# ScalarE's small copies of a macro step: between its two exps, or behind both

**Profiler page.** One profiled execution on the slowest core, in us unless ns is written; L12 is line 12 of the kernel. 1 busy time (PEld: TensorE's weight loads), 2 busy tenths in 40 slices (PEclk: granted clock), 3 DMA queues, 4 the chain that ended last, 5 costly groups with the idle time before them and its releaser, 6 DMA issues.

```text
span 1422.8 us, 33598 instructions
## 1 busy us (share of the span) xinstructions
PE 1246.7 (88%) x12768; PEld 748.5 (53%) x12768; DVE 998.8 (70%) x2282; ACT 859.8 (60%) x1460; POOL 572.9 (40%) x576
## 2 busy tenths in 40 slices
PE   2689999999998999999999999998999999179991
PEld 1235555555555555555555555555555556157871
DVE  5967777777777767777777777777777782524443
ACT  2227777666766667667666666676667668035440
POOL 5133444433643254336433643364336403524441
PEclk9759999999999999999999999999999999579996
DMA  4436676656666556566656665666666652312215
GB/s 106 50 48 81 84 88 85 85 76 80 92 82 78 71 79 87 74 81 88 88 74 78 89 88 73 86 84 85 77 80 93 84 66 103 85 46 56 59 54 148
DMA packets 94528, 114.26 MB, mean 80 GB/s; under 512 B 38388, under 2 KB 63604, under 8 KB 94242
## 3 DMA queue, kind: packets, MB, share of 16 engines
q1 hardware_dynamic: 88962, 103.96, 52.5%
q0 software_dynamic: 5408, 8.15, 2.5%
HBM read 25.57 MB, written 10.30 MB: 25 GB/s over the span
## 4 chain that ended last, share of the span: by engine, by line
PE 74%; DVE 10%; issue 6%; ACT 4%; DMA 2%; POOL 2%; SPq 1%; ACTq 0%; POOLq 0%; DVEq 0%
PE ps L1391 20%; PE ps L1276 18%; PE ps L1377 17%; DVE maxes L910 5%; PE ps L1443 4%; PE ps L1265 4%; PE ps L1254 4%; PE ps L1454 2%; ACT probs L762 2%; POOL sorted_rows L565 2%; PE ps L1463 1%; SPq L529 1%; DMA xs<-in_x 1%; DMA expert_out<-v_ones,t_dest 1%; DVE xn L877 1%
## 5 line engine op out<-in xcount | busy, mean ns | idle before, releaser
L910 DVE TENSOR_REDUCE maxes<-ps 128x1 f32<-128x482 f32 (+3 forms) x1248 | 754.5, 650 | 200.9 <-PE ps L1276 194.7
L762 ACT ACTIVATE probs<-ps 128x800 f32<-128x800 f32 (+1 forms) x768 | 612.6, 839 | 203.7 <-PE ps L1377 200.0
L1276 PE MATMUL ps<-k_hi,q_block 128*128 128x482 bf16 (+3 forms) x1248 | 412.8, 382 | 47.3 <-ACT o_norm L723 28.8
L1377 PE MATMUL ps<-q_stack,k_stack 98*128 98x200 bf16 (+1 forms) x3072 | 359.7, 251 | 4.1 <-issue 3.4
L1391 PE MATMUL ps<-probs,v_ones 128*32 128x200 f32 x6144 | 343.5, 340 | 4.3 <-issue 4.3
L1377 PEld LDWEIGHTS ps<-q_stack,k_stack 98*128 98x128 bf16 (+1 forms) x3072 | 269.4, 101 | 97.7 <-issue 47.5
L589 POOL TENSOR_TENSOR k_mid<-k_full,k_hi 128x361 bf16<-128x361 f32 x128 | 112.2, 877 | 506.8 <-ACT k_hi L682 496.5
L1391 PEld LDWEIGHTS ps<-probs,v_ones 128*32 128x32 f32 x6144 | 161.0, 109 | 151.7 <-issue 77.3
L1276 PEld LDWEIGHTS ps<-k_hi,q_block 128*128 128x128 bf16 (+1 forms) x1248 | 110.1, 99 | 204.1 <-DVE maxes L910 81.9
L594 POOL TENSOR_TENSOR k_lo<-k_rest,k_mid 128x361 bf16<-128x361 f32 x128 | 112.9, 882 | 10.0
L673 ACT ACTIVATE k_full<-ps 128x361 f32<-128x361 f32 (+1 forms) x88 | 50.9, 607 | 104.2 <-PE ps L1254 80.5
(11 more groups left out here) (143 smaller groups left out, 833.9 us busy)
## 6 DMA issues: line engine op xcount, KB each, us to landing
k_stack<-k_hi SPq DMA_DIRECT2D x96, 361.0 KB, 8.7
k_stack<-k_mid SPq DMA_DIRECT2D x64, 361.0 KB, 14.6
ctx<-in_ctx_t SPq DMA_DIRECT2D x64, 180.5 KB, 3.4
k_stack<-k_lo SPq DMA_DIRECT2D x32, 361.0 KB, 17.5
q_stack<-q_part SPq DMA_DIRECT2D x384, 12.5 KB
v_ones<-sorted_rows SPq DMA_DIRECT2D x57, 65.0 KB
k_stack<-expert_out SPq DMA_DIRECT2D x16, 200.0 KB
k_stack<-in_w_t SPq DMA_DIRECT2D x1, 2816.0 KB, 10.5
```

Source lines behind the costliest of these rows:

```text
L762: act.activation(probs[0:r, u % 4, :].rearrange("p (a n) -> p a n", a=2), ps[0:r, 2 * (u % 2):2 * (u % 2) + 2, 0:CT], ACT.Exp).then_inc(ex ...
L910: dve.tensor_reduce(maxes[0:r, b % 2, t, c:c + 1], ps[0:r, BANKS["s", b, n][0], 0:CH[c]], AX.X, ALU.max).then_inc(sm_taken, 1)
L1276: pe.matmul(ps[0:r, BANKS["s", b, n][0], 0:CH[c]], rows, k_hi[:, b % 2, CO[c]:CO[c] + CH[c]], start=True, stop=True).then_inc(sm_made, 1)
L1377: mm = pe.matmul(ps[0:r, 2 * (u % 2) + n // 2, (n % 2) * PW:(n % 2 + 1) * PW], k_stack[0:KROWS, i % 2, hp, at_:at_ + r], q_stack[0:KROWS, ...
```

**Old kernel.**

| | before |
|---|---|
| median of 3 runs | 1421.04 us (1418.22 to 1421.8) |
| the profiled execution's own time | 1424.66 us |
| span of the profiled execution | 1422.8 us |
| TensorE busy | 1246.7 us, 88% |
| VectorE busy | 998.8 us, 70% |
| ScalarE busy | 859.8 us, 60% |
| GpSimd busy | 572.9 us, 40% |
| mean granted clock of TensorE | 0.954 |
| chain that ended last | PE 74%, DVE 10%, issue 6%, ACT 4% |

**Reference program.**

```python
x = x + tanh(g_xattn) * xattn(layernorm(x), ctx)      # x (32, 100, 128), ctx (32, 1444, 64)
#   Q = x Wq^T;  K, V = split(ctx Wkv^T);  softmax(Q K^T / sqrt(8)) V, per head;  then Wo
x = x + tanh(g_ffn) * ffn(layernorm(x))
#   mixed = h wqkv^T -> q, k, v of 8 each;  logits = softmax(q k^T) v;  the two best experts
#   out = sum over the two of score * ((silu(a) * g) w2_e^T),  (a, g) = split(h w1_e^T)
```

**Patch.** ScalarE's loop ran exp, (late high parts of the keys), exp, and then all copies of positions "a", "b" and "c". Now the copies of position "a" (turned heads, turned norm, mixed rows) stand between the two exps, behind the late high parts. Those of "b" and "c" stay behind the second exp. The order of every other engine is as before. At position "a" the plan also lists score products "s", for which ScalarE does nothing.

```diff
             late = []
+
+            def take(kind, b, n):
+                if kind == "k":
+                    take_k(b, n)
+                    late.append((b, n))
+                elif kind == "v":
+                    take_v(b, n)
+                elif kind == "z":
+                    take_heads(b)
+                elif kind == "n":
+                    take_turned(b)
+                elif kind == "r":
+                    take_mixed(b)
+                elif kind == "c":
+                    take_spots(b)
+
             for i in range(B):
                 for m in range(KT):
                     exps(i, 2 * m)
-                    for b, c in late:
-                        high_k(b, c)
-                    late = []
+                    while late:
+                        high_k(*late.pop(0))
+                    for use in PLAN.get((i, m, "a"), ()):
+                        take(*use)
                     exps(i, 2 * m + 1)
                     if m == 0 and i >= 1:
                         copy_o(i - 1)
-                    for pos in "abc":
-                        for kind, b, n in PLAN.get((i, m, pos), ()):
-                            if kind == "k":
-                                take_k(b, n)
...
-                            elif kind == "c":
-                                take_spots(b)
+                    for pos in "bc":
+                        for use in PLAN.get((i, m, pos), ()):
+                            take(*use)
```

**Forecast.** TensorE, busy for 88% of the span, was taken to bound the kernel. Turned heads (15.5 us) and turned norm (4.4 us) summed to 20 us, from 1421.0 to about 1401 us; predicted 1402 us, range 1396 to 1412 us.

**Outcome.** Faster: a run takes 1.3% less time than it did.

The kernel after the change takes 1403.55 us (median, 1397.75 to 1406.16), against 1421.42 us for the kernel before beside it (1418.22 to 1422.28). The ratio is 0.9873, with a 95% interval of 0.9838 to 0.9907: faster by 1.3%, 17.9 us.

What follows compares the result with a forecast made beforehand.

Steps and rivals of the forecast that it cites:

- The main cause: Macro step 2: TensorE idles 0.96 us for ScalarE's copy of the turned heads; 0.5 us an element, 31 times, 15.5 us.
- the sum: Whole kernel: 15.5 us for turned heads plus 4.4 us for the turned norm, stated as 20 us.
- an idle stretch of TensorE, which works in order, counts in full: Any macro step: TensorE's idle time counts in full unless a later wait takes it back.
- VectorE's maximum caps the gain at 0.5 us an element: Macro step 2: copy 0.66 us earlier, but VectorE had idled only 0.54 us before the maximum; 0.5 us counted.
- The turned norm: Turned norm's copy: one exp (0.84 us) leaves the way, against VectorE idle of 0.58 us; 0.55 us, 8 times, 4.4 us.
- The second exp, late by a small copy: ScalarE's second exp starts 0.26 us later, but its results are wanted only a macro step later.
- The mixed rows: Copies of the mixed rows: they have no wait in the list and give nothing.
- the sum reaches the end undiminished: Whole kernel: the summed 20 us come off the time in full, from 1421.0 to about 1401 us.
- The strongest rival: Following steps: VectorE, 70% busy, becomes TensorE's wait and the gain is given back; about 1419 us; 0.08 within 0.3%.

**Why the prediction was right, and where two of its steps were not.**

The forecast was 1402 us, within 1396 to 1412 us, and 0.90 for faster by more than 0.3%; the kernel takes 1403.55 us against 1421.42 us. The main cause is the one that was named: in macro step 2 of each element TensorE stood idle until ScalarE had copied the turned heads out of a PSUM bank that a score product needed. With the copy between the two exps the idle time fell from 0.96 to 0.23 us an element (28.8 to 6.9 us in the loop). With that copy alone moved, and the two others left behind both exps, the kernel takes 1403.48 us. That the number fell so near is in part luck: the sum counted 19.9 us where the two waits gave 27.0, and it had no term for the 9.1 us that were given back.

**That an idle stretch of TensorE, which works in order, counts in full: right within the element.** With ScalarE's order left as before, and TensorE's sixteen small products of that macro step put ahead of the score product that waits, the copy is as late as ever, but TensorE has work meanwhile, and the kernel takes 1405.4 us. It is the waiting engine's idle time that is bought back, by either way.

**That VectorE's maximum caps the gain at 0.5 us an element: wrong.** The prediction held that the key products behind need the bank of the score product that had waited (the third of the macro step), so that VectorE, with 0.54 us to spare, would limit them. The plan of the banks says otherwise: the key products of that macro step go to the two other banks (4 and 6 in 23 of 29 elements, while that score product has 5; 5 and 6 in the other six, while it has 4), and their wait is for the maxima of the two score products before. TensorE reached the first key product 0.73 us earlier, in each of the 29 elements that have both. Its wait fell by 21.9 us in the loop, where 15.5 us were counted; it occurs 30 times and not 31, as the last element has no next one whose score product could wait. The copy came sooner by 0.72 us (1.65 to 0.93 us after the turn) against the 0.66 us that the prediction had worked out by halving the stretch of the two exps.

**The turned norm, 0.55 us each in 8 times: too low for the same reason.** TensorE's idle time there fell from 1.23 to 0.50 us, 5.1 us in the loop, in 7 times: no score product follows the eighth.

**The second exp, late by a small copy: costs nothing, as said. The mixed rows: nothing, as said.** With SyncE's copies that fill the stacks of keys and queries for the next element cut to an eighth of their rows, an element with both a turned norm and mixed rows becomes 1.45 us shorter, 0.73 for each of the two waits, so the rows add nothing and cost nothing, though ScalarE now waits for them between its exps (3.9 us in 8 times, against 0.7 us once).

**That the sum reaches the end undiminished: wrong, and this made up for the first error.** The waits fell by 27.0 us, but 17.9 us came. The prediction put TensorE's stalls that no instruction ends at nothing, though the trace of before has 9.0 us of them in the loop (4.3, 3.4 and 1.3 us); after the change they are 13.7 us. With the copies into the stacks cut, neither kernel has such a stall, and the change brings 30.4 us (1411.97 to 1381.59 us). In the loop the whole copies cost 11.1 us before the change (1078.8 against 1067.7 us) and 20.9 us after it (1059.7 against 1038.8 us); by the medians of the runs it is 9.2 and 22.0 us. Of the 9.8 us between the two costs of the loop, 5.3 are idle time of TensorE and 4.5 longer busy time of the same instructions (1015.4 us busy before and 1018.2 after with the whole copies, 1012.9 and 1011.2 with the cut ones). Behind stalls of 2.86 and 2.76 us its granted clock was 0.91 (450 to 470 and 490 to 510 us), and 1.00 between them.

That these copies cause the stalls is shown by the cut. It also leaves old values in the stacks, and no run changed the values alone. By the traces, what TensorE waits for is its own instructions: one packet of 16 KB of the instruction queue comes to 256 of its records, all 18 stalls of the two kernels fall on the 194th or 195th record of such a run of 256, and TensorE goes on 1.2 to 1.9 us after the packet that belongs there by its order has landed. No run changed the instruction stream alone. The Trainium skill, "Runtime: NRT & Kernel Launch", section "Instruction fetch mechanics", says that each engine's sequencer streams its instructions in 16 KiB blocks through a DMA queue of its own, at a cost "mostly hidden". The packets agree; the cost is hidden for 82 of the 93 runs of 256 in the loop after the change, the other 11 cost 13.7 us, and with the cut copies it is hidden for all 93. Why the kernel with the shorter elements meets more and longer stalls is open; one trace of each was taken.

The strongest rival that the prediction named, that VectorE soon becomes what TensorE waits for, did not come true: TensorE's wait for the maxima before its score products went from 4.4 to 4.9 us.

The step to learn from is the cap of 0.5 us. "The engine beside it had only so much slack" is a limit only for those who wait for that engine's result; the plan of the banks was there to tell that the key products do not.

**What to carry to other kernels.**

When an engine that executes in order idles for a small copy, look for work that the copying engine does first and nobody needs yet: moving the copy ahead of it gave 0.73 us each time, and giving the idle engine its own later work first gave 0.82 us. Before a gain is capped by a third engine's slack, follow the buffer: which instruction waits for that very result? And a gain that is exact in each step may still shrink at the end where transfers crowd the chip, so take a trace's idle rows without a releaser as a term of the sum.

**What was not expected of the hardware.**

TensorE stops for 0.2 to 2.9 us though it waits for no other engine's result, 7 times in the loop before and 11 times after, always at the same place of a run of 256 of its records, and goes on 1.2 to 1.9 us after a 16 KB packet of its instruction queue has landed. It does so only in the kernels whose large SBUF copies are whole; the same copies at an eighth of their rows remove all such stalls, and the spread of the runs goes from 1397.75-1406.16 to 1379.41-1382.47 us. The transfer engines need not be full: they were 97% busy around the stall of 2.86 us, but 46% busy from 785.6 to 788.8 us of the kernel before, around a stall of 1.29 us. Behind the stall of 2.86 us sixteen products took 1.48 instead of 0.82 us, and the granted clock from 450 to 470 us was 0.91, where TensorE had been idle for that stall.
